# Metaformer block on one core: the experts' output bias moves from a TensorE pass to GpSimd

## What was changed

The matmul that opens each yp bank with b2 is left out, and the first product with w2 starts the bank. b2 is loaded once as a copy on each of the 112 partitions. GpSimd multiplies this copy by the gates (4 tiles x 4 experts x 96 channels in the first half, 3 tiles in the second), adds the four experts' products in two steps, and adds the sum to the tokens of that half. In each half it waits for the fourth segment of the first half, or the third of the second, to have been added, and VectorE's last segment waits for GpSimd. Products and sum of the first half stand between the second norm's reciprocal square root and the window addition `x3`; those of the second half stand around the next two reciprocal square roots. The preparation of the high and low rows of b2 on ScalarE and GpSimd goes. Declarations of semaphores are cut below.

```diff
@@ -124,7 +124,7 @@
 
 GATE_COLS = TILES * EXPERTS
 
-LOW_ROW = 32
+BIAS_DONE = 8
 
 LN_VAR = 4
 
...
@@ -165,9 +165,7 @@
         w1h = sb("w1h", [KROW, EXPERTS, HID], F32R)
         w1l = sb("w1l", [KROW, EXPERTS, HID], F32R)
         w2s = sb("w2s", [128, EXPERTS, HCH, CH])
-        b2_raw = sb("b2_raw", [128, EXPERTS, CH])
-        b2s = sb("b2s", [128, EXPERTS, CH], F32R)
-        pick = sb("pick", [128, TP], F32R)
+        b2s = sb("b2s", [TP, EXPERTS, CH])
         fw1_raw = sb("fw1_raw", [128, HCH, CH])
         fw2_raw = sb("fw2_raw", [CH, HID])
         fb1_raw = sb("fb1_raw", [KROW, HID])
...
@@ -194,6 +192,8 @@
         ul = [sb(f"ul{i}", [KROW, TOK], F32R) for i in range(GROUP)]
         gates = [sb(f"gates{i}", [TP, GATE_COLS]) for i in range(GROUP)]
         gt = [gates[i][:, :].rearrange("p (t e) -> p t e", e=EXPERTS) for i in range(GROUP)]
+
+        product = sb("product", [TP, HALF[0][1], EXPERTS, CH])
 
         hbuf = [sb(f"h{i}", [128, 448]) for i in range(4)]
 
...
@@ -436,9 +435,8 @@
             sp.dma_start(w2s[:, :, :, :].rearrange("p e k d -> p (e k) d"),
                          w2.rearrange("e (k p) d -> p (e k) d", p=128)).then_inc(loaded, 16)
             sp.dma_start(fb2s[:, :], fb2.partition_broadcast(TP)).then_inc(loaded, 16)
-            sp.wait_ge(b2_zeroed, 1)
-            for row in (0, LOW_ROW):
-                sp.dma_start(b2_raw[row:row + 1, :, :], b2.rearrange("(o e) d -> o e d", o=1)).then_inc(bias_loaded, 16)
+            sp.dma_start(b2s[:, :, :].rearrange("p e d -> p (e d)"),
+                         b2.rearrange("e d -> (e d)").partition_broadcast(TP)).then_inc(bias_loaded, 16)
 
             run_steps(sp, step)
             for i in range(GROUP):
...
@@ -521,14 +519,11 @@
                         if c == 0 and (steady or n * SEGS + seg >= 2):
                             pe.wait_ge(part_ready, n * SEGS + seg - 1)
                         tiles = HALF[h][1] - HALF[h][0]
-                        if c == 0:
-                            mm(yp[seg % 2][0:TP, 0:tiles * CH].rearrange("p (t c) -> p t c", c=CH), pick[:, :],
-                               b2s[:, e, :].unsqueeze(1).to_broadcast([128, tiles, CH]), start=True, stop=False,
-                               skip_group_check=True)
                         for i in range(tiles):
 
                             last = mm(yp[seg % 2][0:TP, i * CH:(i + 1) * CH], hbuf[k % 4][:, i * TP:(i + 1) * TP],
-                                      w2s[:, e, c, :], start=False, stop=(c == HCH - 1), skip_group_check=True)
+                                      w2s[:, e, c, :], start=(c == 0 and i == 0), stop=(c == HCH - 1),
+                                      skip_group_check=True)
                         if c == HCH - 1:
                             last.then_inc(yp_ready, 1)
                         if k + 3 < CHUNKS:
...
@@ -794,7 +789,6 @@
                         hidden(k, sa)
                     pe.wait_ge(w1l_set, EXPERTS)
                     pe.wait_ge(loaded, 16 * WEIGHT_LOADS)
-                    pe.wait_ge(bias_split, 2)
 
             pe.wait_ge(warm_set, 1)
             keep_warm(9)
...
@@ -906,8 +900,6 @@
                     act.wait_ge(w1_loaded, 16 * W1_LOADS)
                     nc.scalar.copy(gws[:, 0, :], gw_raw[:, :]).then_inc(gws_set, 1)
                     nc.scalar.copy(w1h[:, :, :], w1_raw[:, :, :]).then_inc(w1h_set, 1)
-                    act.wait_ge(bias_loaded, 16 * 2)
-                    nc.scalar.copy(b2s[:, :, :], b2_raw[:, :, :]).then_inc(bias_split, 1)
                     act.wait_ge(signsT_ready, 1)
                     nc.scalar.copy(fw1h[0:CH, :], hp[2][0:CH, 0:HID])
                     nc.scalar.copy(fw1l[0:CH, :], hp[2][0:CH, 0:HID])
...
@@ -1151,6 +1143,8 @@
                         dve.wait_ge(x1_ready, 2 * img + 2)
                     else:
                         dve.wait_ge(seg_added, SEGS * img + seg)
+                    if seg == SEGS - 1:
+                        dve.wait_ge(bias_steps, BIAS_DONE * img + BIAS_DONE)
                     dve.wait_ge(part_ready, SEGS * img + seg + 1)
                     v.tensor_tensor(tok[slot][:, t0:t1, :], tok[slot][:, t0:t1, :], part[seg][:, :, :],
                                     ALU.add).then_inc(seg_added, 1)
...
@@ -1397,14 +1391,6 @@
             gp.memset(minus_half[:, :], -0.5).then_inc(pool_queue, 1)
             pool.wait_ge(pool_queue, 1)
             gp.memset(xpad[:, :, :], 0.0)
-            gp.memset(b2_raw[:, :, :], 0.0).then_inc(b2_zeroed, 1)
-            pool.wait_ge(b2_zeroed, 1)
-            gp.memset(pick[:, :].bitcast(F32), 0.0).then_inc(pool_queue, 1)
-            pool.wait_ge(pool_queue, 2)
-            gp.memset(pick[0:1, :].bitcast(F32), 1.0).then_inc(pool_queue, 1)
-            pool.wait_ge(pool_queue, 3)
-            gp.memset(pick[LOW_ROW:LOW_ROW + 1, :].bitcast(F32), 1.0).then_inc(pool_queue, 1)
-            pool.wait_ge(pool_queue, 4)
             for i in range(1, GROUP):
                 gp.memset(uh[i][CH:KROW, :].bitcast(F32), 1.0)
                 last = gp.memset(ul[i][CH:KROW, :].bitcast(F32), 0.0)
...
@@ -1423,6 +1409,28 @@
                     pool.wait_ge(rstd_ready[k], 2 * img + 1)
                     gp.tensor_tensor(shift[k][:, :], nmean[k][:, :], rstd[k][:, :], ALU.mult).then_inc(rstd_ready[k], 1)
 
+            def bias_products(c, slot, h):
+
+                t0, t1 = HALF[h]
+                shape = [TP, t1 - t0, EXPERTS, CH]
+                c.done(gp.tensor_tensor(product[:, 0:t1 - t0, :, :], b2s[:, :, :].unsqueeze(1).to_broadcast(shape),
+                                        gt[slot][:, t0:t1, :].unsqueeze(3).to_broadcast(shape), ALU.mult))
+                c.wait()
+
+            def bias_sum(c, slot, h):
+
+                t0, t1 = HALF[h]
+                for half in (EXPERTS // 2, 1):
+                    c.done(gp.tensor_tensor(product[:, 0:t1 - t0, 0:half, :], product[:, 0:t1 - t0, 0:half, :],
+                                            product[:, 0:t1 - t0, half:2 * half, :], ALU.add))
+                    c.wait()
+
+            def bias_add(c, slot, h):
+
+                t0, t1 = HALF[h]
+                c.done(gp.tensor_tensor(tok[slot][:, t0:t1, :], tok[slot][:, t0:t1, :], product[:, 0:t1 - t0, 0, :], ALU.add))
+                c.wait()
+
             def step(n, j, g, steady):
                 a, b, d = n + 1, n - 1, n - 2
                 doing_a, doing_m = has_a(n, steady), has_m(n, steady)
...
@@ -1431,18 +1439,31 @@
                     rsqrt(3, b)
                 if doing_a:
                     rsqrt(2, a)
+                if doing_m:
+                    c = Count(pool, bias_steps, BIAS_DONE * n)
+                    pool.wait_ge(gate_steps, GATE_DONE * n + GATE_DONE)
+                    bias_products(c, j, 0)
+                    bias_sum(c, j, 0)
+                    pool.wait_ge(seg_added, SEGS * n + len(HALF) * EXPERTS // 2)
+                    bias_add(c, j, 0)
                 if doing_b:
                     if steady or b >= GROUP:
                         pool.wait_ge(x3_kept, b - 2)
                     pool.wait_ge(x3_steps, X3_DONE * b + X3_DONE)
                     gp.tensor_tensor(x3[sb_][:, :, :], tok[sb_][:, :, :], ratio[:, :, :], ALU.add).then_inc(x3_ready, 1)
+                if doing_m:
+                    bias_products(c, j, 1)
                 if has_c(n + 1, steady):
                     rsqrt(4, b)
                 if has_l(n, steady):
                     rsqrt(1, n + 2)
+                if doing_m:
+                    bias_sum(c, j, 1)
+                    pool.wait_ge(seg_added, SEGS * n + SEGS - 1)
+                    bias_add(c, j, 1)
+                    assert c.n == BIAS_DONE
                 if not steady and n == -1:
                     pool.wait_ge(rstd_ready[1], 4)
-                    pool.wait_ge(bias_split, 1)
                     pool.wait_ge(bias_high_ready, 1)
                     gp.tensor_tensor(fw1l[CH:KROW, :], fb1_raw[CH:KROW, :], fw1h[CH:KROW, :].bitcast(F32),
                                      ALU.subtract).then_inc(bias_low_ready, 1)
...
@@ -1459,10 +1480,7 @@
             gp.memset(u2h[CH:KROW, :].bitcast(F32), 1.0)
             gp.memset(u2l[CH:KROW, :].bitcast(F32), 1.0).then_inc(rows_set, 1)
             pool.wait_ge(rows_set, 1)
-            low = slice(LOW_ROW, LOW_ROW + 1)
-            pool.wait_ge(bias_split, 1)
-            gp.tensor_tensor(b2s[low, :, :], b2_raw[low, :, :], b2s[low, :, :].bitcast(F32), ALU.subtract).then_inc(bias_split, 1)
-            pool.wait_ge(bias_split, 2)
+            pool.wait_ge(bias_loaded, 16)
             run_steps(pool, step)
 
 
```

More of the change, by code:

```diff
@@ L272, in metaformer @@
         conv_rest_ready = sem("conv_rest_ready")
-        b2_zeroed = sem("b2_zeroed")
         rowsums_ready = sem("rowsums_ready")
@@ L303, in metaformer @@
         bias_loaded = sem("bias_loaded")
-        bias_split = sem("bias_split")
+        bias_steps = sem("bias_steps")
         sq_ready = sem("sq_ready")
```

## What the kernel has to compute

```python
# x: (16, 28, 28, 96); 4 experts, top 2 of them kept
x = x + conv3x3_depthwise(_ln_c(x), sign(w))
t = _to_tokens(x)                                      # (16, 784, 96)
u = _ln_t(t)
# masked: gates (16, 784, 4), softmax, top 2 kept, normalised
h = gelu(einsum('bsd,edh->ebsh', u, w1) + b1[:, None, None, :])
y = einsum('ebsh,ehd->ebsd', h, w2) + b2[:, None, None, :]
t = t + einsum('bse,ebsd->bsd', masked, y)             # the change is in b2
x = _from_tokens(t, x)
x = x + window_ratio(_ln_c(x))                         # 1x5 and 20-channel sums
t = _to_tokens(x)
x = t + bitlinear(gelu(bitlinear(_ln_t(t), W1, fb1)), W2, fb2)  # group maxima over 3 images
```

## The kernel as it stood

| | |
|---|---|
| median of 3 runs | 817.15 us (816.15 to 819.32) |
| the profiled execution | 816.51 us, span 814.5 us |
| PE busy | 783.0 us (96%) |
| PEld busy | 743.7 us (91%) |
| DVE busy | 672.2 us (83%) |
| ACT busy | 544.6 us (67%) |
| POOL busy | 163.5 us (20%) |
| chain that ended last | PE 82%, DVE 8%, ACT 6%, issue 2%, POOL 1% |
| mean granted TensorE clock | 0.978 |

### Its profile

How to read it: one execution, slowest core, us unless ns; L and a number is a source line. 1 busy time by engine, 2 the same in 40 slices (tenths; PEclk the granted TensorE clock), 3 DMA queues, 4 the chain that set the end, 5 groups by cost and what they waited for, 6 DMA issues and landing times.

```text
span 814.5 us, 17716 instructions
## 1 busy us (share of the span) xinstructions
PE 783.0 (96%) x6421; PEld 743.7 (91%) x6421; DVE 672.2 (83%) x1747; ACT 544.6 (67%) x1423; POOL 163.5 (20%) x134
## 2 busy tenths in 40 slices
PE   9799999999999999999999999999999999999883
PEld 4699999999999999999999999899999999999772
DVE  6677888888889888888989898798989889756665
ACT  4457576767769495867849586684958678485550
POOL 4201130303121301203121120313112031210200
PEclk9899999999999999999999999999999999999786
DMA  7000000000000000000000000000000000000012
GB/s 146 1 1 2 1 16 2 16 2 16 1 17 2 16 2 13 3 2 19 14 16 16 17 16 2 24 12 16 17 7 25 2 16 17 1 16 2 15 46 59
DMA packets 29427, 12.88 MB, mean 16 GB/s; under 512 B 28726, under 2 KB 29209, under 8 KB 29338
## 3 DMA queue, kind: packets, MB, share of 16 engines
q1 hardware_dynamic: 29338, 11.71, 6.2%
HBM read 6.89 MB, written 4.82 MB: 14 GB/s over the span
## 4 chain that ended last, share of the span: by engine, by line
PE 82%; DVE 8%; ACT 6%; issue 2%; POOL 1%; DMA 0%; ACTq 0%; DVEq 0%; POOLq 0%
PE yp L530 27%; PE hp L503 8%; PE hp L504 7%; PE hp L505 7%; PE aux L575 6%; PE aux L544 5%; PE aux L550 5%; PE aux L494 3%; PE aux L569 2%; PE yp L525 2%; PE aux L570 2%; ACT xn L885 2%; PE aux L771 1%; DVE den L1189 1%; PE aux L770 1%
## 5 line engine op out<-in xcount | busy, mean ns | idle before, releaser
L530 PE MATMUL yp<-w2s,h 128*112 128x96 f32 x2688 | 322.0, 260 | 0.0
L818 ACT ACTIVATE h<-hp 128x448 f32<-128x448 f32 (+1 forms) x384 | 193.1, 503 | 186.9 <-PE hp L505 186.1
L530 PEld LDWEIGHTS yp<-w2s,h 128*112 128x112 f32 x2688 | 307.1, 178 | 3.5
L1421 POOL TENSOR_TENSOR ln_rstd<-ln_var,minus_half 112x7 f32<-112x7 f32 x63 | 112.2, 1782 | 419.4 <-DVE ln_var L1042 419.4
L503 PE MATMUL hp<-uh,w1h 97*128 97x448 f32 (+1 forms) x384 | 163.9, 427 | 0.0
L504 PE MATMUL hp<-ul,w1h 97*128 97x448 f32 (+1 forms) x384 | 131.6, 343 | 0.0
L505 PE MATMUL hp<-uh,w1l 97*128 97x448 f32 (+1 forms) x384 | 131.2, 342 | 0.0
L1065 DVE SCALAR_TENSOR_TENSOR conv<-xpad,taps,conv 96x784 f32<-96x784 f32 x124 | 127.6, 1029 | 3.3
L829 ACT ACTIVATE part<-yp,gates 112x96 f32<-112x96 f32 x448 | 117.0, 350 | 0.8 <-PE yp L530 0.8
L1155 DVE TENSOR_TENSOR tok<-tok,part 112x384 f32<-112x384 f32 (+1 forms) x128 | 70.3, 549 | 48.6 <-ACT part L829 45.7
L505 PEld LDWEIGHTS hp<-uh,w1l 97*128 97x128 f32 x384 | 72.5, 189 | 3.3
(11 more groups left out here) (151 smaller groups left out, 1196.5 us busy)
## 6 DMA issues: line engine op xcount, KB each, us to landing
tok<-in_x_dram SPq DMA_DIRECT2D x16, 294.0 KB, 3.2
out_dram<-y SPq DMA_DIRECT2D x15, 294.0 KB, 2.9
w_raw<-in_L_ffn_w_dram SPq DMA_DIRECT2D x1, 576.0 KB
w2s<-in_L_ffn_w_dram SPq DMA_DIRECT2D x1, 576.0 KB, 7.2
kst<-in_const_dram SPq DMA_DIRECT2D x1, 531.0 KB, 4.5
out_dram<-x SPq DMA_DIRECT2D x1, 294.0 KB, 2.9
fw_raw<-in_L_ffn_W_dram SPq DMA_DIRECT2D x2, 144.0 KB
fb2s<-in_L_ffn_b_dram SPq DMA_DIRECT2D x1, 42.0 KB, 7.3
```

What stands on the lines that cost most here:

```text
L530: last = mm(yp[seg % 2][0:TP, i * CH:(i + 1) * CH], hbuf[k % 4][:, i * TP:(i + 1) * TP], w2s[:, e, c, :], start=False, stop=(c == HCH - 1) ...
L818: nc.scalar.activation(hbuf[k % 4][:, 0:wd], hp[k % 3][:, 0:wd], ACT.Gelu).then_inc(gelu_done, 1)
L1421: gp.tensor_tensor(rstd[k][:, :], var[k][:, :], minus_half[:, :], ALU.pow).then_inc(rstd_ready[k], 1)
```

## Expected

TensorE was taken to set the pace, with VectorE close behind; steps falling from 41.7 to 39.6 us, 16 times 2.1 us, save 34 us, giving 784 us, 8 times in 10 between 773 and 805 us.

## Measured

New time over old: 1.063, so slower.

The changed kernel takes 869.44 us (median of 4 runs, 863.31 to 872.15) against 816.65 us for the kernel before on the same chip: a ratio of 1.063 between the means of the runs, 95% interval 1.056 to 1.070. The forecast was 784 us.

What follows compares the result with a forecast made beforehand.

Steps and rivals of the forecast that it cites:

- the new GpSimd work would lie off the path and lengthen nothing: First half's 7.4 us fits GpSimd's 8.7 us idle before the window addition, 1.3 us spare; little lengthening of VectorE expected.
- The evidence for it: In the profile before, no lengthening of VectorE's instructions was seen beside GpSimd's window addition, so little was expected.
- the missing pass is worth 45.6 us of TensorE's time: Removing 128 TensorE matmuls of 356 ns saves 45.6 us, 2.85 us in each step, on the engine setting the pace.
- the gain of 34 us: Whole-kernel saving: 16 steps, each 2.1 us shorter.
- a quarter of the gain: About this share of the gain goes to VectorE's near-limit load and short waits, such as 0.64 us for ScalarE.
- The step of 41.7 us: Length of a steady step before the change, taken from one first-segment addition to the next.
- The gain of 2.1 us a step: Steady steps shorten from 41.7 to 39.6 us, where TensorE alone would allow 38.9.
- the limit would pass over to VectorE: In steady steps VectorE's unchanged 36.8 us of work makes it 95% busy, close to being the limit itself.
- The way to the slower side: Strongest way to a slower kernel: late window addition stalls VectorE for the fourth norm, about 852 us; slower had chance 0.08.
- half-rate products: Slower case, first cause: GpSimd's products with repeated operands run at half the rate, making the window addition late.
- both engines slowing each other: Slower case, second cause: VectorE and GpSimd slow each other, making the window addition late.
- Its 5 us a step: Slower case: the window addition comes some 5 us late in each of 16 steps, less the 45 us saved.

## Afterwards

### Why the prediction of 784 us was wrong

**That the new GpSimd work would lie off the path and lengthen nothing.** This step failed, and it is the main cause. The work fitted into GpSimd's idle time, as forecast, and its window addition was not late. But a VectorE instruction with two operands in SBUF is held up while a GpSimd instruction reads SBUF, and GpSimd's products start on the same event as the scaling of the second norm's output, 0.13 us ahead of it. The mean scaling went from 858 to 3182 ns, VectorE's busy time from 672.2 to 748.1 us, and the delay came just ahead of the reciprocals that TensorE's next work hangs on. With GpSimd's bias work left out the kernel took 808.6 us; with it 869.4 us, so the work costs 60.8 us. With the same GpSimd time spent on fills that read nothing it took 814.1 us, so 55.3 us of them go with the reading. With one wait added, so that the first half's work starts after the scaling, it took 824.6 us: the order of the two engines is worth 44.8 us. Of VectorE's time the scaling itself gives back 37.2 us of it; the additions of an expert's part, which then meet less of GpSimd's work, give another 16.5 us, and small instructions lose 8. The Trainium skill, page SBUF — State Buffer, section Who interferes with whom, states that a VectorE instruction with two SBUF inputs contends with a GpSimd instruction that reads SBUF and not with one that only writes. The trace agrees: 3182 ns beside the products, 858 ns beside the fills.

**The evidence for it.** The forecast said that no VectorE instruction was seen lengthened beside the window addition. In the stretch that was read, the instructions that overlapped it were subtractions with one operand in PSUM (`ul<-aux,uh`), whose mean is the same in both kernels, 611 and 610 ns for 448 columns. The next two-operand addition started at 465.67 us, when the window addition (464.03 us, 1.62 us long) was over. An earlier step of the same trace had the sign. There the addition starts inside the window addition and takes 0.72 us, where one of the same shape takes 0.46 us alone:

```profile
187.89 0.72 DVE L1155 TENSOR_TENSOR tok<-tok,part 112x288 f32<-112x288 f32 x1 [0.36 <-ACT part L829]
...
461.07 0.46 DVE L1155 TENSOR_TENSOR tok<-tok,part 112x288 f32<-112x288 f32 x1 [0.50 <-ACT part L829]
```

```profile
186.67 1.63 POOL L1438 TENSOR_TENSOR x<-tok,ratio 112x672 f32<-112x672 f32 x1 [6.81 <-DVE ratio L1192]
```

**That the missing pass is worth 45.6 us of TensorE's time.** This term, from which the gain of 34 us was worked out, was mis-sized. The sum of the listed lengths of 128 matmuls at 356 ns counts overlaps; TensorE's busy time fell by 17.3 us, 135 ns each, when only the pass was gone. The forecast set a quarter of the gain aside for waits that do not shrink; about half of it, 8.2 of 17.3 us, came back as idle time of TensorE. The kernel without the pass and without GpSimd's work gained 9 us (808.6 against 817.6). So even with no collision the forecast would have been 25 us too low. The step of 41.7 us was misread too: it runs from a second-segment addition to the next step's first-segment one. From one window addition to the next (464.03 to 511.06 us) a step is 47.0 us. The gain of 2.1 us a step hardly hangs on it.

**That the limit would pass over to VectorE.** Right in kind: between 400 and 600 us it is busy for 189 of 200 us. It isn't the missing pass that brought it there but its own longer instructions: without GpSimd's work its busy time stayed at 673.9 us. With the pass kept and GpSimd's work beside it the kernel took 870.7 us, the same as without the pass.

**The way to the slower side.** It was named, 852 us, as half-rate products or as both engines slowing each other. The first half of it is wrong: the products took 2.75 us where 3.7 were forecast at the full rate. The second half is what happened, by another path than a late window addition. Its 5 us a step had no working: half-rate products would add 3.7 us, of which 1.3 us had room. And it takes off 45 us for a pass that was worth 9. That its 852 us lie near the measured 869 is luck. What it lacked is TensorE's clock: in an early step waits of 1.4 and 1.9 us are followed by 12.3 us at 1.2 GHz, and the step goes from 43.2 to about 52 us, where five of nine later steps grow by 1 us or less. With the added wait in the first five steps alone the kernel took 840.7 us, which is 28.7 of the 44.8 us that it gives in all steps. That the clock makes about 5.5 of an early step's 8.9 us is worked out from rows at both levels; that the waits brought it down is argued from their order, for no run changed the clock alone.

### What to carry to other kernels

Idle time on GpSimd isn't free for work that reads SBUF: look first at what VectorE runs beside it, above all at instructions with two SBUF operands that are released by the same event, for they meet in nearly every step. One wait that orders the two can be worth most of what the work costs: here 44.8 of 60.8 us. And price a matmul that is taken out by no more than the distance from its start to the next one's, not by its listed length (here 0.36 us listed, 0.20 us to the next start, 0.14 us saved); and if TensorE waits already, ask whether the delay comes where its clock will fall.

### What the runs showed that was not expected

- The scaling seems to wait for the whole of a GpSimd instruction that started 0.13 us ahead of it: 2.75 us of products, and it ends 0.72 us behind them. An expert's addition that met the window addition and the products behind it took 1.39 us and not 0.46.
- GpSimd seems to be held up as well, but less: in the changed kernel the 768-element sum takes a mean of 2319 ns, and 1921 ns with the wait added.
- Fills leave the two-operand scaling alone, but a VectorE instruction with one input, 112x28, goes from a mean of 224 to 864 ns in that kernel, and to 836 ns with GpSimd's real work and the added wait. Why it does wasn't tried.
- GpSimd's products of two repeated operands run at 2753 / 1536 = 1.8 ns an element, faster than its sum of two plain operands at 1921 / 768 = 2.5 ns.
